# Last attention dealt in slots of two masked blocks and two score blocks, with four banks in rotation

## What was changed

`ST3_HEADS` is the order in which the heads get their masked blocks, `ST3_BANK` the bank of each. The first eight heads are now dealt in slots of two masked blocks beside the scores of two further heads, and the last eight in two slots of four masked blocks with no scores beside them. The masked blocks rotate over the banks 4 to 7. The turned maxima go to banks 6, 4, 0 and 2, the products with the values to bank 1 and, for the last four heads, bank 6. The second transpose of maxima is issued in the middle of a slot. The third copy of turned maxima moves from ScalarE to VectorE, ahead of the last maximum. The matmuls of zeros between the slots are gone, seven of 128 x 512.

```diff
--- before.py
+++ after.py
@@ -249,12 +249,15 @@
 
             return slice(LANE * (h % G3), LANE * (h % G3) + LANE)
 
-        def turned_max3():
-
-            return bank(7)[:, 3 * P:3 * P + P // 2].bitcast(BF16)
-
-        ST3_HEADS = (1, 2, 3, 0, 5, 6, 7, 4, 9, 10, 11, 8, 13, 14, 15, 12)
-        ST3_BANK = (4, 5, 6, 4, 5, 6, 4, 5, 6, 4, 5, 0, 4, 5, 6, 1)
+        def turned_max3(e):
+
+            return bank(TURN3[e])[:, 3 * P:3 * P + P // 2].bitcast(BF16)
+
+        ST3_HEADS = (2, 3, 0, 1, 6, 7, 4, 5, 8, 9, 10, 11, 12, 13, 14, 15)
+        ST3_BANK = (4, 5, 6, 7, 4, 5, 6, 7, 4, 5, 6, 7, 0, 3, 4, 5)
+        TURN3 = (6, 4, 0, 2)
+        VALUE3 = (1, 1, 1, 6)
+        TOKEN3, OT3_BANK = (7, 2), 0
 
         Q3_BANK, K3_BANK = 5, (2, 3)
 
@@ -697,21 +700,24 @@
                 return mm(bank(h % G3)[:, cols], qm3[lane(h), h // G3, :], kT3[lane(h), cols])
 
             def l3_turn_max(e):
+                claim(eng, TURN3[e], "mT3", e + 1)
                 eng.wait_ge(sem("ms3"), e + 1)
-                pe.transpose(turned_max3(), ms3[:, e, :], identb[:, :]).then_inc(sem("m3_tr"), 1)
-
-            def l3_keys(places, beside=()):
+                pe.transpose(turned_max3(e), ms3[:, e, :], identb[:, :]).then_inc(sem("m3_tr"), 1)
+
+            def l3_keys(places, beside=(), turn=None):
 
                 for n in places:
                     claim(eng, ST3_BANK[n], "exp3", n + 1)
-                for h in beside:
-                    l3_scores(h)
                 eng.wait_ge(sem("mT3"), places[0] // G3 + 1)
                 for n in places:
                     h = ST3_HEADS[n]
                     mm(bank(ST3_BANK[n]).rearrange("p (k q) -> p k q", q=P), onesb[lane(h), :],
                        mt3[lane(h), h // G3, :].unsqueeze(1).to_broadcast([LANE, NT, P]), True, False)
+                for h in beside:
+                    l3_scores(h)
                 for kt in range(NT):
+                    if kt == 2 and turn is not None:
+                        l3_turn_max(turn)
                     for n in places:
                         h = ST3_HEADS[n]
                         last = mm(bank(ST3_BANK[n])[:, tile_cols(kt)], kT3[lane(h), tile_cols(kt)], qm3[lane(h), h // G3, :],
@@ -725,20 +731,20 @@
 
             def l3_values(e):
 
-                if e == NG3 - 1:
-                    eng.wait_ge(sem("os3"), 1)
+                if e in (0, NG3 - 1):
+                    claim(eng, VALUE3[e], "os3", 1 if e == 0 else 2)
                 eng.wait_ge(sem("exp3"), (e + 1) * G3)
                 for kt in range(NT):
                     for n in range(e * G3, (e + 1) * G3):
                         h = ST3_HEADS[n]
                         g = h % G3
-                        last = mm(bank(7)[PAD * g:PAD * g + PAD, tile_cols(e)], v3[:, kt, h, :], p3[:, n % NP3, kt, :],
+                        last = mm(bank(VALUE3[e])[PAD * g:PAD * g + PAD, tile_cols(e)], v3[:, kt, h, :], p3[:, n % NP3, kt, :],
                                   kt == 0, kt == NT - 1)
                 last.then_inc(sem("pv3_mm"), 1)
 
             def l3_tokens(last_turn):
 
-                k = 1 if last_turn else 0
+                k = TOKEN3[last_turn]
                 claim(eng, k, "otok3", 1 + last_turn)
                 eng.wait_ge(sem("os3"), 1 + last_turn)
                 for e in ((NG3 - 1,) if last_turn else range(NG3 - 1)):
@@ -760,49 +766,42 @@
 
             l3_first(range(0, 4))
             keep_warm(4, 3)
-            keep_warm(5, 0)
-            keep_warm(6, 0)
-            claim(eng, 7, "os3", 2)
+            for k in range(5, 8):
+                keep_warm(k, 0)
             for h in range(4, 8):
                 l3_first((h,))
                 zeros_beside(h)
             eng.wait_ge(sem("consts3"), 3)
             l3_turn_max(0)
             keep_warm(5, 2)
-            l3_keys((0, 1, 2), (8,))
-            zero_matmuls(7, 2)
-            l3_turn_max(1)
-            l3_keys((3,), (9, 10, 11))
-            eng.wait_ge(sem("mT3"), 2)
-            zero_matmuls(7, 3)
-            l3_keys((4, 5, 6), (12,))
+            l3_keys((0, 1), (8, 9))
+            l3_keys((2, 3), (10, 11), 1)
+            l3_keys((4, 5), (12, 13))
+            l3_keys((6, 7), (14, 15))
+            l3_turn_max(2)
             eng.wait_ge(sem("vv"), 2 * G)
             eng.wait_ge(sem("ones_v"), 4)
             l3_values(0)
-            l3_turn_max(2)
-            l3_keys((7,), (13, 14, 15))
             l3_keys((8, 9, 10, 11))
+            l3_turn_max(3)
             l3_values(1)
-            l3_turn_max(3)
-            claim(eng, 2, "oT", G + 1)
-            zero_matmuls(2, 2)
             l3_keys((12, 13, 14, 15))
             l3_values(2)
             l3_tokens(False)
             l3_values(3)
             l3_tokens(True)
-            keep_warm(7, 3)
-
-
+            keep_warm(5, 3)
+
+            claim(eng, OT3_BANK, "oT", G + 1)
             eng.wait_ge(sem("otok3"), 2)
-            pe.transpose(bank(2)[:, 0:P], o3[:, :, :].rearrange("p h d -> p (h d)"), ident)\
+            pe.transpose(bank(OT3_BANK)[:, 0:P], o3[:, :, :].rearrange("p h d -> p (h d)"), ident)\
                 .then_inc(sem("oT_mm"), 1)
             claim(eng, 1, "xr", G * 4 + 1)
             eng.wait_ge(sem("oT"), G + 1)
             mm(bank(1)[:, 0:P], oT[:, 0:P], W("wao")).then_inc(sem("proj_mm"), 1)
-            keep_warm(7, 9)
+            keep_warm(6, 9)
             norm_turn(5, 0, 1)
-            keep_warm(7, 3)
+            keep_warm(6, 3)
             eng.wait_ge(sem("hT"), G * 5 + 1)
             for h in range(2):
                 for k, first, user in ((FC_GATE[h], 4, "sg3"), (FC_BANK[h], 0, "gT3")):
@@ -982,7 +981,7 @@
 
             def l3_mT(e):
                 eng.wait_ge(sem("m3_tr"), e + 1)
-                act.copy(mt3[:, e, :], turned_max3()).then_inc(sem("mT3"), 1)
+                act.copy(mt3[:, e, :], turned_max3(e)).then_inc(sem("mT3"), 1)
 
             def l3_exp(n):
                 eng.wait_ge(sem("st3"), n + 1)
@@ -992,18 +991,15 @@
                                ACT.Exp, scale=float(D3) ** -0.5).then_inc(sem("exp3"), 1)
 
             l3_mT(0)
-            for n in range(3):
+            for n in range(2):
                 l3_exp(n)
             l3_mT(1)
-            for n in range(3, 7):
-                l3_exp(n)
-            l3_mT(2)
-            for n in range(7, H3):
+            for n in range(2, H3):
                 l3_exp(n)
 
             act.activation(table[:, 0:1], ones[:, 0:1], ACT.Silu)
             eng.wait_ge(sem("oT_mm"), G + 1)
-            ident_act(oT[:, 0:P], bank(2)[:, 0:P], W("bv3")).then_inc(sem("oT"), 1)
+            ident_act(oT[:, 0:P], bank(OT3_BANK)[:, 0:P], W("bv3")).then_inc(sem("oT"), 1)
             norm_evac(5, 0, 1)
             for c in range(4):
                 eng.wait_ge(sem("fc_mm"), 2 * (c // 2) + 1)
@@ -1597,11 +1593,15 @@
                 eng.wait_ge(sem("s3_mm"), h + 1)
                 dve.tensor_reduce(nm3[:, h:h + 1], bank(h % G3), X_AXIS, ALU.max, negate=True).then_inc(sem("max3"), 1)
 
-            for h in range(H3):
+            def l3_mT(e):
+                eng.wait_ge(sem("m3_tr"), e + 1)
+                dve.tensor_copy(mt3[:, e, :], turned_max3(e)).then_inc(sem("mT3"), 1)
+
+            for h in range(H3 - 1):
                 l3_maximum(h)
-
-            eng.wait_ge(sem("m3_tr"), NG3)
-            dve.tensor_copy(mt3[:, NG3 - 1, :], turned_max3()).then_inc(sem("mT3"), 1)
+            l3_mT(2)
+            l3_maximum(H3 - 1)
+            l3_mT(3)
 
             def l3_heads(es, k, n):
                 eng.wait_ge(sem("ot3_mm"), n)
@@ -1611,11 +1611,11 @@
                 tt(o3[:, hs, :], o[:, :, 0:D3], rc3[:, hs].unsqueeze(2).to_broadcast([P, hs.stop - hs.start, D3]), ALU.mult)                    .then_inc(sem("otok3"), 1)
 
             eng.wait_ge(sem("pv3_mm"), NG3 - 1)
-            dve.tensor_copy(os3[:, 0:NG3 - 1, :].rearrange("p e q -> p (e q)"), bank(7)[:, 0:(NG3 - 1) * P]).then_inc(sem("os3"), 1)
-            l3_heads(slice(0, NG3 - 1), 0, 1)
+            dve.tensor_copy(os3[:, 0:NG3 - 1, :].rearrange("p e q -> p (e q)"), bank(VALUE3[0])[:, 0:(NG3 - 1) * P]).then_inc(sem("os3"), 1)
+            l3_heads(slice(0, NG3 - 1), TOKEN3[0], 1)
             eng.wait_ge(sem("pv3_mm"), NG3)
-            dve.tensor_copy(os3[:, NG3 - 1, :], bank(7)[:, (NG3 - 1) * P:T]).then_inc(sem("os3"), 1)
-            l3_heads(slice(NG3 - 1, NG3), 1, 2)
+            dve.tensor_copy(os3[:, NG3 - 1, :], bank(VALUE3[NG3 - 1])[:, (NG3 - 1) * P:T]).then_inc(sem("os3"), 1)
+            l3_heads(slice(NG3 - 1, NG3), TOKEN3[1], 2)
 
 
             eng.wait_ge(sem("proj_mm"), G + 1)
```

## The program it belongs to

```python
q = _rope(q.reshape(B, T, n_head, hd)).transpose(0, 2, 1, 3)
k = _rope(k.reshape(B, T, n_head, hd)).transpose(0, 2, 1, 3)
v = v.reshape(B, T, n_head, hd).transpose(0, 2, 1, 3)
attn = jnp.einsum('bhqd,bhkd->bhqk', q, k) * (1.0 / np.sqrt(hd))
attn = jax.nn.softmax(attn, axis=-1)
out = jnp.einsum('bhqk,bhkd->bhqd', attn, v)
out = out.transpose(0, 2, 1, 3).reshape(B, T, C)
return out @ w_ao + b_ao
```

## Where the time went without the edit

| | before |
| --- | --- |
| time, median of 3 runs | 134.51 us (134.22 to 135.95) |
| time of the profiled execution | 134.28 us |
| span of its slowest core | 132.5 us |
| spans of the eight cores | 131.6 to 132.5 us |
| PE busy | 121.3 us (92%) |
| DVE busy | 89.6 us (68%) |
| ACT busy | 60.9 us (46%) |
| POOL busy | 39.9 us (30%) |
| granted TensorE clock, each of 40 slices | 9 tenths or more of full speed |

### Its profile

One profiled execution on the slowest core, in us unless ns is written; L12 is line 12 of the kernel. 1 busy time (PEld: TensorE's weight loads), 2 busy tenths in 40 slices (PEclk: granted clock), 3 DMA queues, 4 the chain that ended last, 5 costly groups with the idle time before them and its releaser, 6 DMA issues.

```text
span 132.5 us, 2744 instructions; the slowest of 8 cores (131.6 to 132.5 us)
## 1 busy us (share of the span) xinstructions
PE 121.3 (92%) x1016; PEld 84.6 (64%) x1016; DVE 89.6 (68%) x248; ACT 60.9 (46%) x126; POOL 39.9 (30%) x77
## 2 busy tenths in 40 slices
PE   6999999998989799899998989899899999796892
PEld 2148989997756257576793665589654558664371
DVE  0369699987989999665896798724695945504322
ACT  4227125573982968582912100490236075477150
POOL 1144356932116799203703002322300111100110
PEclk9999999999999999999999999999999999999999
DMA  4999999700000000000000000000000000000000
GB/s 124 213 219 347 313 276 336 265 5 0 0 7 0 0 0 0 0 5 0 2 0 0 2 5 0 0 0 0 0 5 0 0 5 0 5 5 0 0 0 20
DMA packets 2536, 7.15 MB, mean 54 GB/s; under 512 B 236, under 2 KB 1500, under 8 KB 2268
## 3 DMA queue, kind: packets, MB, share of 16 engines
q1 hardware_dynamic: 2380, 6.72, 17.3%
q10 hardware_dynamic: 144, 0.27, 0.7%
HBM read 6.92 MB, written 0.07 MB: 53 GB/s over the span
## 4 chain that ended last, share of the span: by engine, by line
PE 74%; DVE 15%; ACT 4%; issue 4%; POOL 1%; POOLq 0%; DVEq 0%
PE pp L303 64%; DVE window L1172 4%; DVE early L1172 3%; PE pp L475 2%; PE pp L382 2%; PE pp L569 1%; DVE early L1536 1%; DVE xn L1178 1%; POOL rstd L1016 1%; ACT early L904 1%; PE pp L508 1%; DVE mx L1488 1%; ACT window L991 1%; ACT window L935 1%; DVE squares L1402 1%
## 5 line engine op out<-in xcount | busy, mean ns | idle before, releaser
L303 PE MATMUL pp<-zeros 128*128 128x512 bf16 (+1 forms) x96 | 25.0, 402 | 1.5 <-POOL zeros L1018 1.0
L1016 POOL TENSOR_TENSOR rstd<-var,mhalf 128x2 f32<-128x2 f32 (+1 forms) x11 | 7.7, 702 | 46.5 <-DVE var L1178 46.5
L827 ACT ACTIVATE hT<-pp,shf,scl 128x256 f32<-128x256 f32 (+1 forms) x11 | 6.1, 555 | 25.9 <-PE pp L475 25.9
L303 PEld LDWEIGHTS pp<-zeros 128*128 128x128 bf16 (+1 forms) x96 | 8.8, 102 | 8.9 <-issue 2.8
L1598 DVE TENSOR_REDUCE nm<-pp 128x1 f32<-128x512 f32 x16 | 10.0, 685 | 5.5 <-PE pp L303 5.5
L991 ACT ACTIVATE window<-pp 128x512 f32<-128x512 f32 x16 | 8.5, 600 | 6.3 <-PE pp L303 6.3
L303 PE MATMUL pp<-hT,w_sb 128*128 128x256 f32 (+1 forms) x48 | 9.9, 353 | 0.0
L303 PEld LDWEIGHTS pp<-hT,w_sb 128*128 128x128 f32 x48 | 7.5, 190 | 2.3 <-ACT hT L827 1.8
L303 PE MATMUL pp<-kT,early 32*128 32x128 f32 (+1 forms) x80 | 8.8, 352 | 0.1
L303 PE MATMUL pp<-early,qT 128*128 128x512 f32 x16 | 7.7, 602 | 0.7 <-ACT early L904 0.7
L893 ACT ACTIVATE gT<-pp,w_sb 128x256 f32<-128x256 f32 x16 | 7.1, 473 | 1.6 <-PE pp L303 1.6
(11 more groups left out here) (230 smaller groups left out, 264.9 us busy)
## 6 DMA issues: line engine op xcount, KB each, us to landing
wm_sb<-wm SPq DMA_DIRECT2D x1, 1290.0 KB, 10.8
w_sb<-w SPq DMA_DIRECT2D x1, 1078.5 KB, 17.0
rw_sb<-rows SPq DMA_DIRECT2D x1, 832.0 KB, 13.6
w_sb<-w SPq DMA_DIRECT2D x1, 790.5 KB, 14.6
early<-adj SPq DMA_DIRECT2D x2, 384.0 KB
w_sb<-w SPq DMA_DIRECT2D x1, 706.0 KB, 18.2
w_sb<-w SPq DMA_DIRECT2D x1, 311.0 KB, 4.9
xT<-xt ACTq DMA_DIRECT2D x1, 266.0 KB, 3.5
```

Source lines behind the costliest of these rows:

```text
L303: return pe.matmul(o, l, r, start=start, stop=stop)
L827: return act.activation(o, i, ACT.Identity, bias=bias, scale=scale)
L1016: return pool.tensor_tensor(o, a, b, op)
```

## Forecast, written ahead of the run

TensorE's slots and its waits for ScalarE were taken to bound the end: six slots (7.8) and two value blocks (2.1) save 2.9 us, less 0.5 us of remaining waits, so 2.4 us off 134.5 gives 132.1 us, range 131.2 to 133.8.

## Measured

The kernel now needs 1.3% less time.

| | before | changed |
| --- | --- | --- |
| median of all runs | 135.23 us (4 runs) | 132.88 us (132.63 to 133.16, 4 runs) |
| ratio to before | 1 | 0.9872, 95% interval 0.9834 to 0.9910 |
| ratio, measured again on another occasion | 1 | 0.9909, 95% interval 0.9873 to 0.9944 |
| time of the profiled execution | 134.28 us | 133.06 us |
| span of its slowest core | 132.5 us | 131.2 us |

The kernel became 1.3% faster, about 1.7 us; one run of before took 147.08 us and is left out of the ratio, and it is why the median of all four lies above the 134.51 us of the first three. The granted clock is full speed on all cores of the changed kernel.

What follows compares the result with a forecast made beforehand.

Steps and rivals of the forecast that it cites:

- TensorE and its waits for ScalarE set the end here: Between 105 and 120 us, TensorE's slots and its waits for exponentials to empty one of three banks set the end.
- Six slots of about 1.3 us and two value blocks of 1.05 us, 9.9 us together: From 105.33 us, six slots (7.8) and two value blocks (2.1) end at 115.2 us, against about 118.15 us before.
- The zeros go, and with them 0.43 us of the chain: Between TensorE's slots, the change removes the matmuls of zeros, two of which stand in the chain of waits for 0.43 us.
- 0.5 us of waits stay: Second transpose waits for first exponential, its copy queues on ScalarE, and eight maxima of 0.61 us pace VectorE: 0.5 us.
- the forecast stretch: From the first copy of turned maxima to the last four exponentials, forecast to start near 115.8 us, against 118.18 us before.
- The tail behind the last exponentials is unchanged, and the clock does not fall: Behind the last four exponentials (2.07 us) the tail stays unchanged; the central forecast includes no fall of the granted clock.
- 132.1 us, 2.4 us off: Whole kernel: 2.4 us off 134.5 us; chances 0.36 faster by over 2%, 0.59 within 2%, 0.05 slower by over 2%.
- The danger: Without zeros, the granted clock falls to half for some 5 us of tail matmuls: about 137 us.

## Looking back

### Why the gain came, and why it was smaller than forecast

Terms used here: a slot is a round of matmuls of 32 rows each for up to four heads, in the four bands of the PE array; a masked block is a head's scores with keys on the partitions, which ScalarE's exponential then reads out of its bank; a score block is a head's scores with queries on the partitions, of which VectorE takes the maximum; a value block is the 32 matmuls of four heads' exponentials with the values. TensorE transposes these maxima for four heads at a time, and ScalarE or VectorE copies them. The stretch runs from the start of the first of these copies to the start of the last four exponentials.

**The main cause of the measured gain is that the masked blocks of the first eight heads no longer stand waiting for the exponential that empties their bank.** That takes both halves of the change, the fourth bank and the deal of two masked and two score blocks. The stretch took 13.26 us before and 11.43 us after. With the old deal of three and one, but all else as in the changed kernel, it took 12.26 us; with the new deal on three banks, 13.6 us, with a standstill of 0.7 us before each of three slots. So the fourth bank and what came with it gave 1.0 us (1.2 us counted from the old kernel without its matmuls of zeros, at 13.48 us), and the even deal, which needs it, the other 0.83 us.

Of the 1.83 us, 1.50 us arose up to the slots of the last eight heads and 0.33 us in them: there the last slot now needs the bank of the second, no longer of the third, of the four exponentials before it, and so begins 1.34 us after their start in place of 1.68 us.

Point by point:

- *TensorE and its waits for ScalarE set the end here.* Right. In the slots of the first eight heads and the first value block TensorE stood idle 1.00 of 8.58 us before, with five matmuls of zeros of 0.21 us each filling more of the wait, and 0.30 of 7.17 us after, with none; the granted clock was full in both.
- *Six slots of about 1.3 us and two value blocks of 1.05 us, 9.9 us together.* Right in kind, 0.47 us too high. A slot with nothing to wait for takes 1.24 us, one of the last two slots 1.23 and 1.22 us, and a value block 1.01 us: 4 x 1.24 + 2.45 + 2.02 is 9.43 us. A masked matmul of 32 rows takes 0.27 us in the records, and 32 of them in four bands 1.07 us: four start within 0.04 us of each other, two of either kind, and the next four 0.11 us later (110.00 and 110.04, then 110.11 and 110.15 us, in a slot of the changed kernel). By the Trainium skill, "TensorE: Matmul & The Clock Gate", Part 3 on packing small matmuls, tiles in different row groups run concurrently. The trace agrees with that, as far as the starts go; the ends of matmuls are modelled in the profile.
- *The zeros go, and with them 0.43 us of the chain.* Wrong as a reason. With only the seven zeros taken out, the kernel before became 0.22 us slower in this stretch (ratio 1.0045, 1.0002 to 1.0089). They stood in waits that ended with an exponential. The forecast's total was built from the other side, from slots and blocks, so this did not move it, but the chain of waits had been read wrongly: it follows the last releaser, and work that only fills a wait can stand in it.
- *0.5 us of waits stay.* This is the step that failed, the mis-sized term: it was 1.51 us. From the start of the first slot to the end of the sixth 10.94 us passed, against 10.4 forecast. Less the 9.43 us of slots and blocks that leaves 1.51 us: three transposes at 0.16 us, which the sum had left out (0.48 us); 0.14 us in the second slot for the first exponential, which was forecast; 0.12 and 0.31 us at the third and fourth slot, the latter in part for VectorE's maxima, also forecast; and 0.22 and 0.24 us before the two slots of four, which was not. There the masked blocks take the banks of exponentials issued just before. With other banks for these eight heads alone the stretch fell to 10.98 to 11.07 us and the time from 132.81 to 132.04 us. The 0.45 us of the stretch compare with the 0.55 us by which the forecast stretch (10.88 us, from 104.92 to 115.8) was too short. The transposes are the smaller share: with the three later ones and their copies left out the stretch fell by only 0.24 us, and in that trace TensorE stood 0.42 us in a wait for a maximum and 0.36 us in one for an exponential.
- *The two errors together.* The waits were 1.01 us more than forecast and the slots and blocks 0.47 us less, so the sum missed by only 0.54 us. That they partly cancelled was luck.
- *The tail behind the last exponentials is unchanged, and the clock does not fall.* Right within 0.1 us. ScalarE's read-out of the attention's transposed output follows the start of the last four exponentials by 5.03 or 5.04 us in the changed kernel, by 4.97 or 4.98 us before. The granted clock of every core was 0.998 or more in all 14 runs of the changed kernel. The danger was real all the same. With the new deal on three banks, where the zeros are gone and the waits stay, some core had 0.975 to 0.987 in each of four runs, and on one traced core the clock was at half from 113 to 116 us and the stretch 15.11 us. With only the zeros taken out of the old kernel, some core had 0.963 to 0.987 in four of ten runs, against none of 19 of the old kernel beside it (on two other chips the old kernel had such a core in 3 of 20). That the short waits kept the clock up is the likely reading, but no run was made to test it.
- *132.1 us, 2.4 us off.* The measured 132.88 us lies in the range of 131.2 to 133.8 us and within 2% of before, as forecast; the gain was 1.7 us, about 70% of the forecast.

Not settled: how the 1.0 us splits between the fourth bank itself, the other banks of the maxima and the values, the third copy on VectorE, and the new order of TensorE's work (the first value block now stands behind the fourth slot and no longer before it, the last two transposes before their value blocks and no longer behind). No kernel here had these apart. In the same way the 0.83 us of the deal holds the second transpose's place in the middle of a slot.

### What to carry to other kernels

When blocks rotate over banks, write down for each bank which instruction empties it and how long before its next writer that instruction ends; here a bank whose reader was issued just before its next writer cost 0.7 us a slot on three banks and still 0.22 to 0.24 us in the slots of four, and for these another choice of bank was free. Deal work in slots that load every consumer evenly: three score blocks at once made one queue late for everything behind them. Filler work in a wait is not a saving to be had, even when the chain of waits goes through it, and it may be what holds the clock; take it out together with the waits, and look at the granted clock of every core. A transpose of 0.16 us in the middle of a tightly packed engine belongs in the sum.

### What the hardware showed that was not expected

- Zeros in front of a wait made the matmul behind it start sooner. Where the last slot waited for an exponential, it started 0.10 us after its end with two matmuls of zeros ahead of it, and 0.21 us after it without; at the third slot, behind three zeros, it was 0.20 us (108.80 to 109.00 us) against 0.31 us (109.04 to 109.35 us). The two together are the 0.22 us that the old kernel lost when its zeros were taken out. Why was not tried. In the changed kernel, where no zeros stand there, the two slots of four start 0.26 and 0.25 us after the exponential that they need (112.05 to 112.31 and 114.70 to 114.95 us).
- A short wait for an exponential appears in the chain of waits as "issue" (0.24 and 0.18 us). Only the kernel with other banks for the last eight heads, where the gaps vanished, showed it as a wait. And in the kernel with the old deal on four banks a wait put down to ScalarE (0.82 us) was one for VectorE, as moving the value block to another bank showed (0.16 us after the transpose in place of 1.05 us): with several semaphores the name in the bracket is a guess to be tested.
- TensorE's granted clock fell behind short pauses on one core and not on another with the same program. On three banks three pauses of about 0.7 us each left TensorE busy 2.72 of 4 us on one core (108 to 112 us), and its clock was 0.50 from 113 to 116 us; another core with the same pauses stayed at 1.00.
- Where the granted clock was full, the stretch reproduces within 0.1 us from core to core, and in the changed kernel from one occasion to another, where the times scatter by half a microsecond and more (one core of the three-bank kernel, at 13.83 us, is the exception). That made differences of 0.2 us readable from a single profile.
